# Time convolution of a two-layer RWKV-like block: the mean is subtracted on GpSimd instead of VectorE, with three z buffers

**Trace summary.** The page is one execution under the profiler, slowest core; times in us unless marked ns, Lnnn a source line. Parts: engine busy times, 40 slices in busy tenths (PEclk is TensorE's granted clock), DMA queues, the critical chain, the costliest instruction groups (busy, mean ns, idle before and its releaser), DMA issues. The chain is left out here.

```text
span 6598.5 us, 132201 instructions
## 1 busy us (share of the span) xinstructions
PE 5752.8 (87%) x49916; PEld 3246.0 (49%) x49916; DVE 4530.8 (69%) x7863; ACT 4464.7 (68%) x10040; POOL 74.6 (1%) x151
## 2 busy tenths in 40 slices
PE   7888888888898888898888888898888998888988
PEld 5555544545444555444464555444454445554444
DVE  3777667677667776667747776667776677776676
ACT  2776667776767776767727776767766677767676
POOL 0000000000000000000000000000000000000000
PEclk9999999999999999999999999999999999999999
DMA  3221222211222212222232212222212222112221
GB/s 133 78 57 53 61 70 71 77 52 52 65 65 78 65 52 59 65 71 77 85 89 77 68 49 64 60 71 77 63 48 59 71 71 78 52 53 65 71 71 39
DMA packets 306999, 442.46 MB, mean 67 GB/s; under 512 B 8352, under 2 KB 271008, under 8 KB 271264
## 3 DMA queue, kind: packets, MB, share of 16 engines
q1 hardware_dynamic: 306336, 433.62, 22.7%
HBM read 299.38 MB, written 134.22 MB: 66 GB/s over the span
## 5 line engine op out<-in xcount | busy, mean ns | idle before, releaser
L352 ACT ACTIVATE mid<-pf,cols 128x1024 f32<-128x1024 f32 x1024 | 1119.6, 1106 | 335.8 <-PE pf L807 319.2
L298 ACT ACTIVATE to<-z,vec 128x128 f32<-128x128 f32 x2048 | 816.9, 482 | 762.6 <-DVE z L541 762.6
L298 ACT ACTIVATE to<-z,tap 128x128 f32<-128x128 f32 x2048 | 987.2, 482 | 278.9 <-DVE z L541 278.9
L807 PE MATMUL pf<-xt,w_up 64*128 64x512 f32 x4096 | 1093.3, 628 | 77.1 <-ACT mid L352 77.1
L298 ACT ACTIVATE z<-z,vec 128x128 f32<-128x128 f32 x2048 | 836.4, 482 | 370.8 <-DVE z L541 366.4
L817 PE MATMUL py<-mid,w_down 128*64 128x512 f32 x4096 | 1003.9, 611 | 0.0
L679 PE MATMUL pa<-xa,w_proj 128*128 128x128 f32 x4352 | 978.6, 310 | 16.5 <-issue 10.8
L680 PE MATMUL pa<-xa,w_proj 128*128 128x128 f32 x4352 | 918.3, 296 | 0.0
L664 PE MATMUL pg<-to 128*64 128x65 f32 x4096 | 380.3, 262 | 471.0 <-DVE to L600 469.2
L679 PEld LDWEIGHTS pa<-xa,w_proj 128*128 128x128 f32 x4352 | 741.6, 212 | 82.0 <-issue 41.9
L768 PE MATMUL pf<-to,w_main 128*128 128x512 f32 x1024 | 583.2, 651 | 217.7 <-ACT mid L330 134.7
(11 more groups left out here) (118 smaller groups left out, 7700.8 us busy)
## 6 DMA issues: line engine op xcount, KB each, us to landing
xa<-x_dram SPq DMA_DIRECT2D x68, 1024.0 KB, 6.3
xa<-x_mid_dram SPq DMA_DIRECT2D x68, 1024.0 KB, 6.3
xt<-x_dram SPq DMA_DIRECT2D x64, 1024.0 KB, 6.3
x_mid_dram<-xt SPq DMA_DIRECT2D x64, 1024.0 KB, 5.1
xt<-x_mid_dram SPq DMA_DIRECT2D x64, 1024.0 KB, 6.2
out_dram<-xt SPq DMA_DIRECT2D x64, 1024.0 KB, 5.1
w_proj<-w_proj_dram SPq DMA_DIRECT2D x8, 2072.0 KB, 14.0
w_out<-w_out_dram SPq DMA_DIRECT2D x2, 2048.0 KB, 11.9
```

The source lines that it names most:

```text
L298: last = nc.scalar.activation(dst(i), z[:, s % 2, i, :], ACT.Identity, bias=bias[:, c:c + 1], scale=scale[:, c:c + 1])
L352: nc.scalar.activation(mid[:, u % 4], pf[:, u % 2], ACT.Gelu_apprx_tanh, bias=cols[:, 1 + u % 2:2 + u % 2]).then_inc(mid_done, 1)
L807: last = mm(pf[:, u % 2, par, :], w_up[own, k * P:(k + 1) * P], xt[own, HC * j:HC * (j + 1), 1:T + 1], start=True, stop=True)
```

**Starting point.**

| what | value |
|---|---|
| time, median of 3 runs | 6596.77 us (6589.6 to 6608.86) |
| the profiled execution's own time | 6600.35 us |
| its span in the profile | 6598.5 us |
| PE busy | 5752.8 us, 87% of the span |
| DVE busy | 4530.8 us, 69% |
| ACT busy | 4464.7 us, 68% |
| POOL busy | 74.6 us, 1% |
| granted TensorE clock | 9 tenths or more in every slice |

**Reference program.**

```python
def layernorm(x, g, b, eps=1e-05):
    m = jnp.mean(x, axis=-1, keepdims=True)
    v = jnp.mean((x - m) ** 2, axis=-1, keepdims=True)
    return (x - m) * lax.rsqrt(v + eps) * g + b

def _forward(x, ...):                       # x: batch 4, time 512, freq 128, hidden 64; d = 8192
    xn = layernorm(x.reshape(b, t, d), ln_attn_g, ln_attn_b)
    ...                                     # k, v, r, decayed scan over time, Wo
    x = x + attn.reshape(b, t, f, h)
    xn = layernorm(x.reshape(b, t, d), ln_freq_g, ln_freq_b).reshape(b, t, f, h)
    ...                                     # 3-tap convolution over frequency, gelu
    x = x + fo
    xn = layernorm(x.reshape(b, t, d), ln_time_g, ln_time_b)
    xt = jnp.swapaxes(xn, 1, 2)
    to = lax.conv_general_dilated(xt, time_W, (1,), [(KS - 1, 0)], ..., feature_group_count=d)  # 3 taps, causal
    to = to + time_b[None, :, None]
    to = layernorm(jnp.swapaxes(to, 1, 2), time_ln_g, time_ln_b)
    x = x + to.reshape(b, t, f, h)
    mid = jax.nn.gelu(x @ ffn_W1 + ffn_b1)
    return x + (mid @ ffn_W2 + ffn_b2)
```

**Patch.** Group 0 stays on VectorE. For groups 1 to 7 GpSimd subtracts the mean, and VectorE only multiplies by rstd, in place. z gets a third place (`s % 3`). GpSimd starts group 1 when VectorE has written both halves of group 0, goes on to group 2 with no wait, and takes each later group s when group s-3 has been fully used by ScalarE and VectorE. The constant 53 becomes 46 because seven subtractions no longer count in VectorE's chain of waits.

```diff
--- before.py
+++ after.py
@@ -44,7 +44,7 @@
 LN_PER_LAYER = 2 + TILES * LN_PER_TILE
 PREP = 17 + NQ - 1
 CHAIN_B = 26
-CHAIN_BATCH = 1 + TPB * (53 + CHAIN_B)
+CHAIN_BATCH = 1 + TPB * (46 + CHAIN_B)
 CHAIN_LAYER = CHAIN_B + BATCH * CHAIN_BATCH
 
 
@@ -72,7 +72,7 @@
         to = sb("to", [P, CH + 2, T + 2])
         w_proj = sb("w_proj", [P, CH, 4 * STATE + 3])
         w_out = sb("w_out", [P, CH // 2, P])
-        z = sb("z", [P, 2, GC, T])
+        z = sb("z", [P, 3, GC, T])
         mid = sb("mid", [P, 4, 2, HC * T])
         vec = sb("vec", [P, 4, CH])
         tap = sb("tap", [P, 4, CH])
@@ -147,6 +147,7 @@
         x2_done = sem("x2_done")
         gram_done = sem("gram_done")
         to_done = sem("to_done")
+        centred_done = sem("centred_done")
         x3_done = sem("x3_done")
         up_done = sem("up_done")
         mid_done = sem("mid_done")
@@ -278,9 +279,24 @@
 
                 for ln in range(2):
                     rstd(layer * LN_PER_LAYER + (ln + 1))
+                def centre_for_time(it):
+
+                    mean = rows[:, T:2 * T].unsqueeze(1).to_broadcast([P, GC, T])
+                    for s in range(1, NG):
+                        if s == 1:
+                            pool.wait_ge(z_ready, (it * 3 + 1) * ZS + 2)
+                            pool.wait_ge(z_used, it * 3 * ZS + ZS)
+                        if s >= 3:
+                            pool.wait_ge(u_saved, it * NG + (s - 2))
+                            pool.wait_ge(to_done, it * NG + (s - 2))
+                        nc.gpsimd.tensor_tensor(z[:, s % 3, :, :], xt[:, GC * s:GC * (s + 1), 1:T + 1], mean,
+                                                ALU.subtract).then_inc(centred_done, 1)
+
                 with pool.Fori(0, TILES) as n:
                     for ln in range(LN_PER_TILE):
                         rstd(layer * LN_PER_LAYER + n * LN_PER_TILE + (2 + ln + 1))
+                        if ln == 0:
+                            centre_for_time(layer * TILES + n)
 
 
         @block.scalar
@@ -289,13 +305,13 @@
 
                 return [(0, HC, 1), (HC, GC, 2)] if s == 0 else [(0, GC, s + 2)]
 
-            def affine(dst, it, phase, s, scale, bias, also=None, part=None):
+            def affine(dst, it, phase, s, scale, bias, also=None, part=None, slot=None):
 
                 for i0, i1, count in halves(s) if part is None else [(*part, s + 2)]:
                     act.wait_ge(z_ready, (it * 3 + phase) * ZS + count)
                     for i in range(i0, i1):
                         c = GC * s + i
-                        last = nc.scalar.activation(dst(i), z[:, s % 2, i, :], ACT.Identity,
+                        last = nc.scalar.activation(dst(i), z[:, s % 2 if slot is None else slot, i, :], ACT.Identity,
                                                     bias=bias[:, c:c + 1], scale=scale[:, c:c + 1])
                         if also is not None:
                             last = also(i)
@@ -335,9 +351,10 @@
                         if s >= 2:
                             act.wait_ge(to_done, it * NG + (s - 1))
                         affine(lambda i: to[:, 1 + GC * s + i, 1:T + 1], it, 1, s, tap[:, 2], tap[:, 3],
-                               lambda i: nc.scalar.activation(tap_ps[:, s % 2, i, 1:T], z[:, s % 2, i, 0:T - 1],
-                                                              ACT.Identity, scale=tap[:, 1, GC * s + i:GC * s + i + 1]))
-                        nc.scalar.activation(ulast[:, GC * s:GC * (s + 1), :], z[:, s % 2, :, T - 2:T],
+                               lambda i: nc.scalar.activation(tap_ps[:, s % 2, i, 1:T], z[:, s % 3, i, 0:T - 1],
+                                                              ACT.Identity, scale=tap[:, 1, GC * s + i:GC * s + i + 1]),
+                               slot=s % 3)
+                        nc.scalar.activation(ulast[:, GC * s:GC * (s + 1), :], z[:, s % 3, :, T - 2:T],
                                              ACT.Identity).then_inc(u_saved, 1)
 
                     for s in range(NG + 2):
@@ -581,14 +598,14 @@
                     for s in range(NG + 1):
                         g = s - 1
                         if s < NG:
-                            dve.wait_ge(z_used, zs(1, s - 2) if s >= 2 else zs(0, NG - 2 + s))
-                            if s >= 2:
-                                dve.wait_ge(to_done, it * NG + (s - 1))
-                                dve.wait_ge(u_saved, it * NG + (s - 1))
                             if s == 0:
+                                dve.wait_ge(z_used, zs(0, NG - 2))
                                 normalise_first(x, 0, ln)
                             else:
-                                normalise(x, GC * s, s, rows)
+                                dve.wait_ge(centred_done, it * (NG - 1) + s)
+                                v.tensor_tensor(z[:, s % 3], z[:, s % 3],
+                                                rows[:, 0:T].unsqueeze(1).to_broadcast([P, GC, T]),
+                                                ALU.mult).then_inc(z_ready, 1)
                         if g >= 0:
                             dve.wait_ge(z_used, zs(1, g))
                             cs = slice(GC * g, GC * (g + 1))
@@ -598,7 +615,7 @@
                             for i in range(GC):
                                 c = GC * g + i
                                 last = v.scalar_tensor_tensor(
-                                    out=tg[:, i, 2:T], in0=z[:, g % 2, i, 0:T - 2], scalar=tap[:, 0, c:c + 1],
+                                    out=tg[:, i, 2:T], in0=z[:, g % 3, i, 0:T - 2], scalar=tap[:, 0, c:c + 1],
                                     in1=tg[:, i, 2:T], op0=ALU.mult, op1=ALU.add)
                             last.then_inc(to_done, 1)
```

**Estimate beforehand.** VectorE's 6.0 us group was taken as the bound, ScalarE next. Head +2.5 us, 2.4 us recovered, about 1.3 us idle again: +1.4 us a stretch, x32 = +45 us, 6642 us, range 6525 to 6740.

**Outcome.** New time over old: 0.9952, so close to no change.

| what | before | after |
|---|---|---|
| time, median | 6596.77 us (6589.6 to 6608.86, 5 runs) | 6568.91 us (6562.33 to 6575.14, 5 runs) |
| ratio, with 95% interval | | 0.9952 (0.9938 to 0.9967) |
| span in the profile | 6598.5 us | 6567.1 us |
| time-convolution stretch, each of the 32 | 57.50 us | 56.31 us |
| DVE busy | 4530.8 us | 4315.7 us |

The kernel became 0.5% faster. A stretch is measured here from VectorE's first subtraction that reads `pg` in the time convolution to the one that opens the next layernorm; it is the same in all 32 places, to 0.1 us. 32 x 1.19 us = 38 us came out of the stretches. About 7 us of that were given back elsewhere in the profiled run.

What follows compares the result with a forecast made beforehand.

Steps and rivals of the forecast that it cites:

- VectorE limits the round, ScalarE is next: Time convolution: VectorE takes 6.0 us a group with no idle time; ScalarE, a little faster, becomes the limit after it.
- GpSimd and a VectorE instruction with two SBUF inputs exclude each other: Time convolution: GpSimd's reads exclude VectorE's multiply and first tap, but not a VectorE instruction with one input from PSUM.
- The head costs 2.5 us a stretch: Head of each stretch: VectorE's first multiply waits for two GpSimd subtractions; ScalarE's work hides about 1.1 us, leaving +2.5 us.
- the 2.4 us that were estimated: Duration assumed for GpSimd's 128x1024 subtraction, which had no profile row, between scaled bounds of 3.7 and 1.7 us.
- upper bound of 3.7 us: Upper bound for GpSimd's 128x1024 subtraction, scaled up from smaller GpSimd instructions; the lower bound was 1.7 us.
- ScalarE recovers 2.4 us of old idle time: Whole stretch: ScalarE catches up the 2.4 us it used to wait for z.
- the ceiling: Most that moving the subtraction of seven groups could bring: 32 x 2.4 = 77 us, then ScalarE is the limit.
- ScalarE idles 1.3 us again in the last groups: Last groups of a stretch: ScalarE again idles about 1.3 us, with VectorE still at 6.0 us a group.
- a VectorE round of 6.0 us: Time convolution after the change: a group costs VectorE 1.25 + 2.4 + 2.35 = 6.0 us, as before.
- The way to the other side: Time convolution: engines do not disturb each other, ScalarE's waits nearly vanish, 67 us saved, 6530 us; faster was given 0.30.
- the forecast's +1.4: Sum of the head, recovered idle time and last-group idle time: +1.4 us a stretch, x32 = +45 us.

**Why the prediction was wrong.**

The forecast was 6642 us, slower by 45 us; the kernel took 6568.91 us, ratio 0.9952 (0.9938 to 0.9967), so the direction was wrong. The time does lie between the stated ends of 6525 and 6740 us, but these reached to both sides of the old time.

**The main cause of the gain.** In the time convolution VectorE's round of 6.00 us per group set the pace, and after the change ScalarE's round of 5.52 us does. All 32 stretches fell from 57.50 to 56.31 us. The change shortens VectorE's round in two ways, and each alone gives nearly the measured gain.

- The first is a wait that went. With two places for z, VectorE had to wait for its own last first-tap instruction before it could write the next group; with three places it doesn't. The third place alone, with nothing moved to GpSimd, gave ratio 0.9937 (0.992 to 0.9953; stretch 56.38 us), and with only that wait put back the ratio was 1.0001 (0.999 to 1.0012; stretch 57.49 us). The forecast did not see this wait at all, because VectorE showed no idle time: it stood in the profile only as a gap of 0.09 us behind the first-tap instructions where an overlap of 0.08 us is possible.
- The second is the subtraction that moved. With that wait put back into the changed kernel, 24 of the 32 stretches still took 56.3 us. So the move gives this length without the first gain too.

That 56.38 and 56.31 us lie so close together is a coincidence of sizes: the first is the old length less six waits (a round of 5.82 us, still VectorE's), the second the whole worth of the change less a loss at the head.

**Where the gain of the moved subtraction went.** On top of the third place, the move to GpSimd brought 0.07 us a stretch (56.38 to 56.31). Its worth is 1.9 us a stretch: with GpSimd's second subtraction started after VectorE's multiply, or with that multiply reading one operand from PSUM, the stretch took 54.47 us, and the ratios to the kernel before were 0.986 and 0.985. The 1.84 us between are lost at the head of each stretch, where the multiply of group 1 takes 3.17 us instead of 1.22, because GpSimd has gone straight on to its second subtraction.

**Point by point.**

- *VectorE limits the round, ScalarE is next.* Right: rounds of 6.00 us became 5.52 us, and VectorE now waits for ScalarE in each.
- *GpSimd and a VectorE instruction with two SBUF inputs exclude each other.* Right, in the head and in the steady rounds. A held multiply finished 1.07 to 1.09 us after GpSimd's instruction did, however long it had waited; the same multiply with one operand in PSUM took 1.22 us beside it. With GpSimd's subtraction doubled in the later groups, the first-tap instructions were held too, 4.08 us instead of 2.17. The Trainium skill, "SBUF — State Buffer", section "Who interferes with whom", says that a VectorE instruction with two SBUF inputs contends with a GpSimd instruction that reads SBUF; the trace agrees, with 3.17 us against 1.22 us.
- *The head costs 2.5 us a stretch.* Too high by 0.7: ScalarE started group 1 1.74 us after the end of its last instruction on group 0, where it had started 0.09 us ahead of that end in the kernel before, so the head cost 1.83 us. GpSimd's subtraction took 2.16 us and not the 2.4 us that were estimated, and it came twice; ScalarE's work on group 0 hid 1.3 us and not 1.1. (The upper bound of 3.7 us for that subtraction, scaled from the 128x64 row, is 3.6 us when it is worked out again, which changes nothing.)
- *ScalarE recovers 2.4 us of old idle time.* Too low: that was the idle time that the rows put down to a wait. The whole stretch could fall by 3.0 us (57.50 to 54.47), because idle time is counted from the end of the instruction in front, and an instruction of ScalarE that waits for nothing starts 0.09 us ahead of that end. With six starts this makes up most of the other 0.6 us. So the ceiling was 97 us and not 77. The start of group 3 in the kernel before, and then in the one that starts GpSimd's second subtraction later:

```profile
2991.13 0.20 ACT L340 ACTIVATE rows_b<-z 128x16 f32<-128x16 f32 x1
2991.70 0.49 ACT L298 ACTIVATE to<-z,tap 128x128 f32<-128x128 f32 x1 [0.38 <-DVE z L541]
```

```profile
2942.74 0.20 ACT L359 ACTIVATE rows_b<-z 128x16 f32<-128x16 f32 x1
2942.85 0.48 ACT L316 ACTIVATE to<-z,tap 128x128 f32<-128x128 f32 x1
```

- *ScalarE idles 1.3 us again in the last groups.* This is the step that failed most. It rested on a VectorE round of 6.0 us, as long as before: 1.25 + 2.4 + 2.35. Where VectorE was behind and nothing else held it, in the kernel that starts GpSimd's second subtraction later, its round measured 5.30 us. From the multiply's start to the end of GpSimd's subtraction it took 3.27 us and not 3.65 (0.24 of the difference is the shorter subtraction); from there to the next multiply it took 2.03 us and not 2.35 (0.17 of the difference is the wait that went). The rest is overlap between neighbours, which a sum of whole durations leaves out. 5.30 is below ScalarE's 5.52, so no idle time came back: 0 instead of 1.3 us.
- *The way to the other side: the engines do not disturb each other, and 67 us are saved.* The kernel did get faster, but not in this way: the engines did disturb each other.

With the measured terms the sum is +1.83 - 3.03 + 0 = -1.20 us a stretch, beside the measured -1.19, and 38 us in 32 stretches. Of the 2.6 us between this and the forecast's +1.4, the last groups make up 1.3 and the two other terms 0.6 to 0.7 each. With the last groups alone put right the forecast would have been +0.1 us a stretch, no change; it took all three errors, which all lay on the same side, to give -1.2.

**What stays open.** The time stretches lost 38.1 us in the profiled run, the span only 31.4. The frequency-convolution stretches added 12 us in that run (2097 to 2109 us in all); most take 65.1 us, and others 66.7 or 68.4 us. These steps go with the granted TensorE clock, the share of full speed that the profile shows for a stretch. In the kernel before, 23 of the 32 took 65.1 us at a mean granted clock of 0.99 to 1.00, and the eight of 66.7 or 66.8 us had 0.97; in the changed kernel seven of 66.7 or 66.8 us had 0.97 and four of 68.4 us had 0.95. The other traces pair nearly all of these lengths with the same clocks. Their sum was 2104 us in the kernel with the third place and the wait put back, whose times equal those of the kernel before, and 2091 us in the one that starts GpSimd's second subtraction later. Why the clock is lower in one such stretch and not in the next was not tried, nor whether the change has a part in it.

**What to carry to other kernels.**

Before work is moved to GpSimd beside VectorE, list which VectorE instructions have two SBUF inputs: in these runs those and GpSimd's subtraction, which reads SBUF, took turns, so GpSimd's work belongs beside instructions that read PSUM, and it matters who starts first at the head, where no slack exists. Look for waits of an engine on its own last instruction: they show no idle time, but a third buffer that removes one may be worth as much as the bigger change it was made for, as it was here. When two engines' rounds are within a tenth of each other, a sum of estimated durations doesn't give the sign, so measure the shorter round where it is not held by the other.

**What the runs showed of the hardware.**

- VectorE's wait for its own preceding instruction cost 0.17 to 0.19 us each time, with six in a stretch: 57.49 us with it, 56.38 without. The Trainium skill, "VectorE: DVE Perf Modes", section "The DRAIN you can't avoid", reports that in a chain of copies a semaphore after each costs nothing extra; here it did cost, so the measurement decides for this form.
- A held instruction's wait stands in its duration, not in idle time: 0.18 us instructions showed 0.89 and 2.09 us, GpSimd's 2.16 us showed 3.04, VectorE's 1.22 us showed 3.17.
- When both engines are released by the same event, a fraction of a microsecond decides which comes first: with the wait put back, VectorE started 0.10 us and GpSimd 0.14 us after the end of VectorE's last first-tap instruction, but at one multiply in 8 of 32 stretches VectorE started only after 0.46 us and was held, and each time it cost 1.4 us.
